# A two-layer graph network on one core: the first batch's preparation and the last batch's tail in a new order

## The chip, the cores and the metric

One core of a Trainium2 chip runs the whole program. The metric is the device time in microseconds (us), the median of several runs of the same program; lower is better. The profile is of one execution more, with its own time.

## What is computed

The input x has 32 batches of 256 x 512 values (channels by nodes). Each batch goes through two layers, each added to its input, after a layer norm and a ReLU:

```python
h = relu(layernorm(x))
q, k = wq . h, wk . h                        # one number per node
att = softmax(leaky_relu(q[None] + k[:, None]))
x = x + relu(adj @ (h @ att.T) + bm)
h = relu(layernorm(x))
z_l, z_g = h @ W_lang.T, h @ W_grav.T        # only z @ z.T of each is used
A_l = relu(cosine(z_l)), A_g = exp(-distance2(z_g) / 2)   # no diagonal, times adj
K = w * rows_to_one(A_l) + (1 - w) * rows_to_one(A_g)
x = x + (K @ (h @ W_V.T)) @ W_O.T
```

## The kernel before

Everything is fp32, and a product is made of three TensorE matmuls of rounded parts: each operand is split into a high part (ScalarE casts it, `high`, L580) and a low part (VectorE subtracts, `low`, L773). So each tile that TensorE makes goes to ScalarE, to VectorE and back.

The weights are prepared once, ahead of the batches. Of W_lang and W_grav the kernel needs the symmetric products U_l and U_g (`make_u`, L420, plain fp32 matmuls in four row blocks d, of 512, 384, 256 and 128 columns; `mask_u` keeps the upper half). Of W_V and W_O it needs their product M (`make_m`). The splits of wl, wg, wv and wo are staged in tiles that later belong to the batches.

The batches are pipelined by hand. The code of each engine is written out in order; the only ties between engines are semaphores. `turn(b)` does the second layer of batch b up to its Gram matrix (`project` with U_l and U_g, `half_gram`, `turn_over`), the attention of batch b+1 (`weighted`, `transpose_y`), the first product of batch b+2 (`adj_h`), and the end of batch b-1 (`transpose_k`, `mix`). Ahead of `turn(0)` a prologue does the attention of batch 0 and `adj_h` of batch 1; `last_turn` does batch 31 and the end of batch 30.

Two quantities must become a row that every partition sees: the k values with the maximum of q (`k_rows`), and the norms of the Gram matrix (`norm_row`). For both the kernel writes a small tile to DRAM and reads it back on all 128 partitions (`write_k`, `read_k`, `write_norms`, `read_norms`), all from the queue of SyncE (SP). ScalarE sorts the norms (`sort_norms`, L656), then VectorE makes the kernel matrices (`kernels`, L880) and K (`combine`, L927).

PSUM has eight banks, named in lists (`GT_BANK`, `U_BANK`, `M_BANK` and so on), and one bank serves several steps.

## Time and profile before

| | us |
|---|---|
| median of 3 runs (1124.71 to 1125.71) | 1125.7 |
| time of the profiled execution | 1123.14 |
| its span in the trace | 1121.4 |
| TensorE busy | 1087.6 |
| VectorE busy | 907.4 |
| ScalarE busy | 607.2 |
| first matmul of `turn(0)` starts | 60.46 |
| first matmul of `last_turn` starts | 1077.77 |

The table is read from left to right in the program: a prologue up to 60.46 us, 31 turns, and a last turn. TensorE is the busiest engine; what matters is where it stands idle or runs at a lower granted clock, since the trace says for each wait which instruction ended it.

### The profile page before, as it was taken

The numbers are of one execution on the slowest core, as the hardware profiler recorded it, in microseconds if no ns is written. First come the engines' busy times: TensorE is split into PE (matmuls) and PEld (weight loads), VectorE is DVE, ScalarE is ACT, GpSimd is POOL, SyncE is SP. The second block draws the span as 40 slices with busy tenths as digits, with TensorE's granted clock in tenths as the row PEclk, the third lists the DMA queues.
The fourth block names the chain that finished last, engine by engine and source line by source line (L and its number), as shares of the span: only waits on it lengthen the run. The fifth ranks groups of instructions, "written<-read, shape, count | busy, mean of one in ns | idle before, by whom it ended". The sixth has DMA issues, their size and how long they took to land.

```text
span 1121.4 us, 19305 instructions
## 1 busy us (share of the span) xinstructions
PE 1087.6 (97%) x7152; PEld 985.7 (88%) x7152; DVE 907.4 (81%) x2700; ACT 607.2 (54%) x1150; POOL 75.2 (7%) x139
## 2 busy tenths in 40 slices
PE   7899999999999999999999999999999999999995
PEld 5788999899998989999999999999999999889974
DVE  4767888888887898888889888888988887888764
ACT  3545555565645566555655655565555555565531
POOL 0000000000000000000000000000000000000000
PEclk9899999999999999999999999999999999999997
DMA  7001222012122102222210121122022222012101
GB/s 236 20 12 22 60 60 60 17 44 60 60 60 59 45 17 59 59 60 60 60 47 17 56 60 59 60 59 43 19 59 59 60 60 59 18 43 60 41 29 48
DMA packets 39277, 58.55 MB, mean 52 GB/s; under 512 B 12048, under 2 KB 12560, under 8 KB 39184
## 3 DMA queue, kind: packets, MB, share of 16 engines
q1 hardware_dynamic: 39184, 57.31, 18.5%
q8 instruction: 58, 0.95, 0.3%
q14 instruction: 35, 0.29, 0.1%
HBM read 40.37 MB, written 16.92 MB: 51 GB/s over the span
## 4 chain that ended last, share of the span: by engine, by line
PE 77%; DVE 10%; ACT 6%; DMA 5%; issue 1%; POOL 0%; SPq 0%; DVEq 0%; POOLq 0%
PE bank L312 19%; PE bank L314 19%; PE bank L313 18%; PE bank L335 5%; PE bank L336 5%; PE bank L337 5%; DMA k_rows<-k_scratch 3%; PE bank L345 2%; PE bank L355 2%; PE bank L384 2%; DMA k_scratch<-qk 1%; DVE stats L778 1%; ACT pw_hi L565 1%; PE bank L402 1%; ACT t_hi L580 1%
## 5 line engine op out<-in xcount | busy, mean ns | idle before, releaser
L335 PE MATMUL bank<-gt_hi,pw_hi 128*128 128x258 f32 x512 | 145.9, 285 | 6.8 <-DVE pw_lo L773 6.8
L337 PE MATMUL bank<-gt_hi,pw_lo 128*128 128x258 f32 x512 | 145.3, 284 | 0.0
L336 PE MATMUL bank<-gt_lo,pw_hi 128*128 128x258 f32 x512 | 145.2, 284 | 0.0
L773 DVE TENSOR_TENSOR t_lo<-bank,t_hi 128x512 fp32r<-128x512 f32 x128 | 88.1, 689 | 34.2 <-ACT t_hi L580 33.2
L580 ACT CAST v_hi<-bank 128x512 fp32r<-128x512 f32 x64 | 37.6, 587 | 143.8 <-PE bank L314 143.8
L569 ACT ACTIVATE yt<-bank,rinv_col 128x256 f32<-128x256 f32 x128 | 53.4, 471 | 110.3 <-DVE rinv_col L842 110.3
L335 PEld LDWEIGHTS bank<-gt_hi,pw_hi 128*128 128x128 f32 x512 | 97.6, 191 | 8.4 <-DVE t_lo L773 4.2
L312 PE MATMUL bank<-t_hi,h2t_hi 128*128 128x512 f32 x256 | 102.4, 400 | 2.1 <-DVE t_lo L773 2.1
L312 PE MATMUL bank<-m_hi,h2t_hi 128*128 128x512 f32 x256 | 103.5, 404 | 0.0
L538 ACT ACTIVATE h<-xt,shift,rstd 128x512 f32<-128x512 f32 x128 | 97.2, 810 | 11.4 <-DVE shift L803 10.3
L314 PE MATMUL bank<-m_hi,h2t_lo 128*128 128x512 f32 x256 | 101.1, 395 | 0.0
L313 PE MATMUL bank<-m_lo,h2t_hi 128*128 128x512 f32 x256 | 100.9, 394 | 0.0
L314 PE MATMUL bank<-t_hi,h2t_lo 128*128 128x512 f32 x256 | 100.3, 392 | 0.0
L313 PE MATMUL bank<-t_lo,h2t_hi 128*128 128x512 f32 x256 | 99.9, 390 | 0.0
L336 PEld LDWEIGHTS bank<-gt_lo,pw_hi 128*128 128x128 f32 x512 | 97.5, 190 | 0.0
L337 PEld LDWEIGHTS bank<-gt_hi,pw_lo 128*128 128x128 f32 x512 | 97.2, 190 | 0.0
L565 ACT CAST pw_hi<-pw 128x512 fp32r<-128x512 f32 x128 | 73.2, 620 | 39.3 <-DVE pw L833 39.3
L312 PE MATMUL bank<-h2t_hi,ul_hi 128*128 128x256 f32 x320 | 91.0, 285 | 1.8 <-DVE h2t_lo L773 1.8
L725 POOL TENSOR_TENSOR rstd<-var_eps,minus_half 128x2 f32<-128x2 f32 x64 | 44.1, 689 | 716.4 <-DVE var_eps L786 716.4
L314 PE MATMUL bank<-h2t_hi,ul_lo 128*128 128x256 f32 x320 | 91.0, 284 | 0.0
L313 PE MATMUL bank<-h2t_lo,ul_hi 128*128 128x256 f32 x320 | 90.6, 283 | 0.0
L312 PE MATMUL bank<-h2t_hi,ug_hi 128*128 128x256 f32 x320 | 90.3, 282 | 0.0
(146 smaller groups left out, 3065.4 us busy)
## 6 DMA issues: line engine op xcount, KB each, us to landing
xt<-in_x SPq DMA_DIRECT2D x32, 512.0 KB, 6.9
out_x<-result SPq DMA_DIRECT2D x31, 512.0 KB, 6.0
k_rows<-k_scratch SPq DMA_DIRECT2D x32, 320.0 KB, 3.9
stage_b<-norm_scratch SPq DMA_DIRECT2D x32, 256.0 KB, 5.0
stage_a<-in_wl SPq DMA_DIRECT2D x4, 256.0 KB, 3.7
stage_b<-in_wg SPq DMA_DIRECT2D x1, 1024.0 KB, 8.5
xt<-in_wv SPq DMA_DIRECT2D x1, 512.0 KB, 8.0
result<-in_wv SPq DMA_DIRECT2D x1, 512.0 KB, 8.3
```

The source lines that it names most:

```text
L312: nc.tensor.matmul(dst, lh, rh, start=(starts and n == 0), stop=False)
L313: nc.tensor.matmul(dst, lh, rl, start=False, stop=False)
L314: last = nc.tensor.matmul(dst, ll, rh, start=False, stop=(ends and n == len(pairs) - 1))
L335: nc.tensor.matmul(dst, pw_hi[:, j, ms], gt_hi[:, j, :], start=(j == 0), stop=False)
L336: nc.tensor.matmul(dst, pw_hi[:, j, ms], gt_lo[:, j, :], start=False, stop=False)
L337: last = nc.tensor.matmul(dst, pw_lo[:, j, ms], gt_hi[:, j, :], start=False, stop=(j == FT - 1))
L538: nc.scalar.activation(done[0][:, r, :], src[:, r, :], ACT.Relu, bias=shift[:, which, r:r + 1], scale=rstd[:, which, r:r + 1]).then_inc(do ...
L565: nc.scalar.copy(pw_hi[:, j, :], pw[:, j, :]).then_inc(s.pw_hi_done, 1)
L569: nc.scalar.activation(yt[:, m, :], bank[YT_BANK[m]][:, 0:C], ACT.Copy, scale=rinv_col[:, m:m + 1]).then_inc(s.yt_scaled, 1)
L580: nc.scalar.copy(dst, src).then_inc(done, 1)
L725: nc.gpsimd.tensor_tensor(dst, src, minus_half[:, :], ALU.pow).then_inc(done, 1)
L773: nc.vector.tensor_tensor(dst, src, f(hi), ALU.subtract).then_inc(done, 1)
```

## The change

**Loads.** x of batch 0 is issued after the first quarter of wl, then wcat, then the other three quarters, then x of batch 1, wg, the small tensors, wo, wv.

**U_l by quarters.** `make_u` waited for all of wl in its first block. Now `add_rows_to_ul(k)` adds what quarter k gives to all four blocks, in four banks. Quarter 3 follows `adj_h` of batch 0.

**The first rows.** Batch 0 doesn't go through DRAM. TensorE transposes a column that is broadcast over 128 columns against the identity (`row_of`), once for the maximum of q and four times for k + max q.

**The prologue's order.** `adj_h` of batch 1 moves ahead of M, U_g has banks of its own, and the splits of wo and wv are moved behind the attention of batch 0.

**The end.** In `last_turn` the U_g projections have other banks; `low_tg` comes ahead of `combine(e)`; the norms of the last batch become rows by four transposes (`rows_norms`) in place of the round over DRAM; the last K is transposed and split in two halves; the last result goes into h, so that it doesn't wait for the store of batch 30.

```diff
+            load_wl(0)
             load_x(FIRST)
             sp.dma_start(wcat[:, :, :], adj_wq_wk.rearrange("(r p) o -> p r o", p=P)).then_inc(s.weights_in, 16)
+            for k in range(1, FT):
+                load_wl(k)
+            load_x(batch(1))
...
-            write_k(FIRST)
-            read_k(FIRST)
             sp.wait_ge(s.wv_lo_done, FT)
...
-            write_norms(batch(B - 1))
-            read_norms(batch(B - 1))
             store(batch(B - 2))
...
+            def add_rows_to_ul(k):
+
+                pe.wait_ge(wl_in[k], 16)
+                for d in range(FT):
+                    part_of_u(0, stage_a, d, k)
+            def row_of(dst, col):
+
+                return nc.tensor.matmul(dst, col.broadcast_to((P, P)), ident[:, :], is_transpose=True,
+                                        start=True, stop=True)
...
+            add_rows_to_ul(0)
+            add_rows_to_ul(1)
+            add_rows_to_ul(2)
             pe.wait_ge(s.wcat_split, 2)
             adj_h(FIRST, range(FT))
+            add_rows_to_ul(3)
+            pe.wait_ge(s.ident_done, 1)
+            pe.wait_ge(s.gt_lo_done, FT)
+            row_q()
             pe.wait_ge(s.wg_in, 16)
+            make_ug(0, 0, FT // 2)
+            rows_r()
+            make_ug(0, FT // 2, FT)
+            make_ug(1)
+            pe.wait_ge(s.consts_done, 2)
+            pe.wait_ge(s.t_row_done, 1)
+            pe.wait_ge(s.u_lo_done, u_parts(0, 1))
             weighted(FIRST, (0, 1))
             weighted(FIRST, (2,))
             weighted(FIRST, (3,))
+            pe.wait_ge(s.u_lo_done, u_parts(1, 1))
+            adj_h(batch(1), range(FT), GT1_BANK)
+            transpose_y(FIRST)
+            make_ug(2)
+            make_ug(3)
             pe.wait_ge(s.wv_lo_done, FT)
             pe.wait_ge(s.wo_lo_done, FT)
+            pe.wait_ge(s.relu_done, RT)
             make_m(0)
-            transpose_y(FIRST)
             make_m(1)
+            pe.wait_ge(s.gt_lo_done, 2 * FT)
             make_m(2)
+            pe.wait_ge(s.u_lo_done, u_parts(1, FT - 1))
+            transpose_h2(FIRST)
             pe.wait_ge(s.m_lo_done, 2)
-            adj_h(after(FIRST, 1), range(FT))
-            pe.wait_ge(s.u_lo_done, u_parts(1, 3))
             make_m(3)
-            pe.wait_ge(s.gt_lo_done, FT + 2)
-            transpose_h2(FIRST)
...
                 turn_over(b)
+                pe.wait_ge(s.v_lo_done, RT * b.n)
+                values(b, 0)
+                rows_norms(b)
                 pe.wait_ge(s.kt_lo_done, b.n)
                 mix(e, 0)
                 mix(e, 1)
-                values(b, 0)
                 values(b, 1)
-                pe.wait_ge(s.added, RT * b.n)
-                transpose_k(b)
-                pe.wait_ge(s.kt_lo_done, B)
+                transpose_last_k(b)
                 pe.wait_ge(s.v_lo_done, RT * B)
-                mix(b, 0)
-                mix(b, 1)
+                mix_last(b, 0)
+                mix_last(b, 1)
```

**TensorE in the prologue.** Before, from the end of `adj_h` of batch 0 to the attention (`stage_b` holds wg, `gt` and `pw` are the attention's operands):

```order
L312 MATMUL bank<-wcat_hi,h_hi 128x258
L313 MATMUL bank<-wcat_lo,h_hi 128x258
L314 MATMUL bank<-wcat_hi,h_lo 128x258
L420 MATMUL bank<-stage_b 128x512 x4
L420 MATMUL bank<-stage_b 128x384 x4
L420 MATMUL bank<-stage_b 128x256 x4
L420 MATMUL bank<-stage_b 128x128 x4
L335 MATMUL bank<-gt_hi,pw_hi 128x258
```

The same place of the changed kernel (`stage_a` holds wl):

```order
L319 MATMUL bank<-wcat_hi,h_lo 128x258
L419 MATMUL bank<-stage_a 128x512
L419 MATMUL bank<-stage_a 128x384
L419 MATMUL bank<-stage_a 128x256
L419 MATMUL bank<-stage_a 128x128
L436 MATMUL bank<-ident,qk 128x128
L419 MATMUL bank<-stage_b 128x512 x2
L436 MATMUL bank<-ident,r_col 128x128 x4
L419 MATMUL bank<-stage_b 128x512 x2
L419 MATMUL bank<-stage_b 128x384 x4
L340 MATMUL bank<-gt_hi,pw_hi 128x258
```

The last quarter of U_l and five transposes now stand here, and half of U_g (the blocks of 256 and 128 columns) has gone behind the attention.

**VectorE in the last turn, first place.** Before, from the row coefficients of batch 30 to the Gram matrix of batch 31 (`t_lo` are low parts of the projections, `kl` is K, `kt_lo` the low part of its transpose, `stage_a` the Gram matrix):

```order
L914 RECIPROCAL deg_inv<-deg_guard 128x4
L916 TENSOR_TENSOR row_coef<-deg_inv,gate_coef 128x4
L923 TENSOR_SCALAR dist<-stage_b,row_coef 128x256 x2
L927 SCALAR_TENSOR_TENSOR kl<-kl,row_coef,dist 128x256 x2
L773 TENSOR_TENSOR t_lo<-bank,t_hi 128x2x256 x2
L773 TENSOR_TENSOR kt_lo<-bank,kt_hi 128x512
L860 TENSOR_TENSOR stage_a<-bank,stage_a 128x512 x2
```

In the changed kernel:

```order
L833 TENSOR_TENSOR t_lo<-bank,t_hi 128x2x256
L968 TENSOR_TENSOR deg<-row_sum,deg_scale 128x4
L971 TENSOR_SCALAR deg_guard<-deg 128x4
L974 RECIPROCAL deg_inv<-deg_guard 128x4
L976 TENSOR_TENSOR row_coef<-deg_inv,gate_coef 128x4
L833 TENSOR_TENSOR t_lo<-bank,t_hi 128x2x256
L983 TENSOR_SCALAR dist<-stage_b,row_coef 128x256 x2
L987 SCALAR_TENSOR_TENSOR kl<-kl,row_coef,dist 128x256 x2
L920 TENSOR_TENSOR stage_a<-bank,stage_a 128x512 x2
```

Both low parts of the U_g projections now stand ahead of K, and the Gram matrix ahead of `kt_lo`.

**VectorE in the last turn, second place.** Before, its last rows:

```order
L914 RECIPROCAL deg_inv<-deg_guard 128x4
L916 TENSOR_TENSOR row_coef<-deg_inv,gate_coef 128x4
L923 TENSOR_SCALAR dist<-stage_b,row_coef 128x256 x2
L927 SCALAR_TENSOR_TENSOR kl<-kl,row_coef,dist 128x256 x2
L773 TENSOR_TENSOR kt_lo<-bank,kt_hi 128x512
L941 TENSOR_TENSOR result<-bank,xt 128x512 x2
```

In the changed kernel:

```order
L976 TENSOR_TENSOR row_coef<-deg_inv,gate_coef 128x4
L983 TENSOR_SCALAR dist<-stage_b,row_coef 128x256 x2
L987 SCALAR_TENSOR_TENSOR kl<-kl,row_coef,dist 128x256 x2
L833 TENSOR_TENSOR v_lo<-bank,v_hi 128x512 x2
L833 TENSOR_TENSOR kt_lo<-bank,kt_hi 128x256 x2
L1001 TENSOR_TENSOR result<-bank,xt 128x512 x2
L1219 TENSOR_TENSOR h<-bank,xt 128x512 x2
```

The low parts of V and the two adds of batch 30 have moved in between K and the last adds, and `kt_lo` is made in two halves.

## Rows read from the trace of the kernel before

**Rows 1.** The page's first part: busy time of each engine.

```profile
PE 1087.6 (97%) x7152; PEld 985.7 (88%) x7152; DVE 907.4 (81%) x2700; ACT 607.2 (54%) x1150; POOL 75.2 (7%) x139
```

**Rows 2.** Stretches: the first turn, then most of the second; PEclk is the granted clock.

```profile
60.40:93.64 33.24, 31.21 (x204) 28.94 (x205) 21.54 (x59) 15.99 (x31) 3.06 (x5) 0.95 0.10 23
93.64:125.00 31.36, 31.36 (x216) 28.93 (x214) 26.59 (x81) 18.48 (x35) 2.07 (x3) 1.00 0.08 13
```

**Rows 3.** TensorE's waits, 0 to 94 us: total, times, longest.

```profile
PE bank L335 <- DVE pw_lo L773: 2.9, 1, 2.9
PE bank L312 <- DVE h2t_lo L773: 2.2, 2, 1.8
PE bank L312 <- DVE m_lo L773: 1.8, 1, 1.8
PE bank L312 <- DVE h_lo L773: 1.5, 1, 1.5
```

**Rows 4.** Timeline of the prologue: start, length, engine, line, idle time before.

```profile
0.80 1.80 SPq L252 DMA_DIRECT2D stage_a<-in_wl  x4
3.84 10.61 PE L420 MATMUL bank<-stage_a 128*128 128x512 f32 x32 [3.84 <-DMA stage_a<-in_wl]
...
9.04 1.29 DVE L778 BATCH_NORM_STATS2 stats<-xt 128x6 f32<-128x512 f32 x2 [8.02 <-DMA xt<-in_x]
...
9.84 1.28 ACT L608 ACT_TABLE_LOAD   x1 [9.84 <-DMA wcat<-in_adj_wq_wk]
...
11.90 1.52 ACT L538 ACTIVATE h<-xt,shift,rstd 128x512 f32<-128x512 f32 x2
...
15.97 0.36 PE L312 MATMUL bank<-wcat_hi,h_hi 128*128 128x258 f32 x1 [1.52 <-DVE h_lo L773]
...
60.46 0.36 PE L312 MATMUL bank<-h2t_hi,ul_hi 128*128 128x256 f32 x1 [1.81 <-DVE h2t_lo L773]
```

**Rows 5.** The four loads of wl, issue to landing.

```profile
DMA to landing us min/median/max: 3.0/3.7/4.8
```

**Rows 6.** Stretches by the output tile, columns as in rows 2 without POOL.

```profile
31.30:34.40 3.10, 3.10 (x15) 2.97 (x15) 0.53 (x3) 0.26 (x1) 0.50 0.01 3
...
51.80:55.00 3.20, 3.20 (x16) 3.16 (x15) 1.38 (x6) 1.13 (x4) 0.50 0.02 5
...
62.00:65.00 3.00, 3.00 (x16) 3.00 (x16) 0.32 (x1) 0.56 (x1) 0.50 0.00 0
...
1111.20:1116.40 5.20, 3.72 (x10) 2.89 (x11) 0.69 (x1) 0.58 (x1) 0.50 0.00 0
```

**Rows 7.** VectorE's timeline in the first turn.

```profile
61.88 0.39 DVE L822 TENSOR_REDUCE q_max<-k_rows 128x1 f32<-128x128 f32 x1 [1.57 <-DMA k_rows<-k_scratch]
...
68.12 2.49 DVE L773 TENSOR_TENSOR pw_lo<-pw,pw_hi 128x512 fp32r<-128x512 f32 x4
```

**Rows 8.** Timeline of the last turn, all engines.

```profile
1087.26 0.47 PE L312 MATMUL bank<-t_hi,h2t_hi 128*128 128x512 f32 x1 [2.14 <-DVE t_lo L773]
...
1096.82 0.69 POOL L725 TENSOR_TENSOR norms<-sq_guard,minus_half 128x2 f32<-128x2 f32 x1 [24.47 <-DVE sq_guard L874]
...
1105.17 0.69 DVE L880 SCALAR_TENSOR_TENSOR dist<-stage_a,stage_b 128x512 f32<-128x512 f32 x1 [0.31 <-ACT stage_b L656]
...
1110.25 0.87 DVE L927 SCALAR_TENSOR_TENSOR kl<-kl,row_coef,dist 128x256 f32<-128x256 f32 x2
...
1111.27 1.08 PE L402 MATMUL bank<-ident,kl 128*128 128x128 f32 x4 [7.75 <-DVE kl L927]
...
1113.76 0.80 PE L312 MATMUL bank<-v_hi,kt_hi 128*128 128x512 f32 x1 [1.40 <-DVE kt_lo L773]
...
1118.24 0.69 DVE L941 TENSOR_TENSOR result<-bank,xt 128x512 f32<-128x512 f32 x1 [0.75 <-PE bank L314]
```

**Rows 9.** Stores at the end: count, size, us from issue to landing.

```profile
out_x<-result SPq DMA_DIRECT2D x1, 512.0 KB, 5.1
out_x<-result SPq DMA_DIRECT2D x2, 256.0 KB, 2.0
```

319 lines of the change are left out of this document (180 added, 139 removed).

## The prediction, made before the changed kernel was run

> **What bounds the kernel now.** I read the page first: TensorE is busy 97% of the span [rows 1], so a faster VectorE or ScalarE buys nothing while TensorE runs without a gap. Then stretches by turn. The second turn has TensorE busy for 31.36 of 31.36 us at full clock; the first has 31.21 of 33.24 [rows 2]. The change leaves the turns between alone, so all it can move lies ahead of 93.6 us and behind 1077.8 us. Third, who ended TensorE's waits ahead of 94 us [rows 3]: in the prologue (up to the first matmul of the first turn at 60.46 [rows 4]) 1.5 us for the low part of h, 2.9 us for the low part of the attention weights, 1.8 us for that of M, and 2.2 us for the operand of the first turn, together 8.4. Last, the granted clock [rows 6]: it is 0.50, TensorE's lower level of 1.2 GHz, in three stretches of some 3.3 us up to 65 us, each soon after a wait of 1.8 to 2.9 us, and again over most of the last matmuls after a wait of 7.75 us [rows 8]. The wait of 1.5 us [rows 3] was followed by no such fall that I see in the spacing of its matmuls. A low stretch costs half its length, 1.65 us. So the prologue holds 8.4 us of waits and 2 x 1.65 = 3.3 us of lost clock, the first turn 1.65 us of lost clock and 2.0 us of another wait.
>
> **Part 1, loads.** The four quarters of wl (256 KB each, first issue at 0.80) land after 3.0 to 4.8 us [rows 4, 5], so the first at 3.84 (TensorE starts) and the fourth, which is issued near 2.2, near 7.0. x, behind 1 MB, lands at 9.04, and wcat, behind 1.5 MB, at 9.84 [rows 4]. I take the landing time to go by the bytes queued up to the end of a transfer: x, now up to 0.75 MB, lands near 5.9; wcat, up to 1 MB, near 7.0; quarters 1, 2 and 3 near 8.0, 9.0 and 9.8. ScalarE's table load still waits for wcat, then 1.28 us for the table, 0.6 for the cast, 0.7 for VectorE's low part of wcat, which now stands ahead of the shift, 0.2 for the shift: h starts at 9.85, not 11.90 [rows 4]. Of 3.1 us of earlier x, 2.05 arrive; wcat is late next. `adj_h` starts at 13.9 instead of 15.97.
>
> The Trainium skill (DMA: Bandwidth & Descriptors, Anatomy of one DMA) gives a transfer about 2.0 us fixed and its bytes at 436 GB/s, which for 1 MB from the first issue would put wcat at 5.2. By that rule h would start 1.8 us earlier than my sum has it. The trace's fourth quarter, at the same place in the queue, landed near 7.0, so the rule is too fast here, and I take the row.
>
> **Part 2, U_l by quarters.** The same 16 fp32 matmuls, 10.61 us with a start at low clock [rows 4]. Quarters 0 to 2 are done near 12.3, then TensorE waits 1.6 us for h (before 1.5), then `adj_h` until 16.9, quarter 3 until 19.0. Cost: the small waits for quarter 1, 0.2.
>
> **Part 3, first rows.** Five transposes. No row shows one of a broadcast column; the nearest, four of K, took 1.08 us at low clock [rows 8], so about 0.14 each at full clock: 0.7 us. Bounds: nothing, and twice that. What goes is the round over DRAM: the maximum of q is there near 19.7 instead of 26.6 (my reading of the timeline), since only a transpose lies between. VectorE then has parts of U_l ahead of the clamp, and two masks ahead of the weights. I reach the first low part of the weights at 24.9 and the fourth at 28.4. TensorE, with half of U_g and the transposes, arrives at 25.7, and waits 0.6 us inside the attention: the 2.9 us wait and the low clock behind it are gone.
>
> **Part 4, order up to the first turn.** Behind the attention (end 32.1) TensorE has `adj_h` of batch 1, the transposes, two small blocks of U_g, M, the transposes of h: 18.5 us. I followed ScalarE and VectorE through it: h of batch 1 is ready by 30.1, yt by 35.1, the splits of wo and wv by 38.1, relu by 38.5 as TensorE reaches M at 38.7; the h of the second layer is ready at 45.7, before M's third block ends at 47.0; `m_lo` at 47.5, before M's fourth begins at 48.0. The least cover is at M's start, 0.2 us. If it goes, each us late there is a us on the path. So both 1.8 us waits go, and M's fourth block hides the operand of the first turn.
>
> Sum by ledger: 60.46 - 8.4 waits - 3.3 clock + 0.7 transposes + 1.6 + 0.2 + 0.6 + 0.3 new waits (the last for the handover of q) = 52.2. Walking forward gives 50.8. The ledger leaves out two waits of under half a us and starts of groups, and the walk no doubt some. I take 51.2, so 9.3 us gained.
>
> **Part 5, the first turn.** Its maximum of q starts at 61.88, 1.4 us behind TensorE's start, and the low parts of the weights end at 70.6 [rows 7], when TensorE, slowed by the low clock, has just begun the attention. Now VectorE must first take M's last low part, after the fourth block: q's maximum starts again some 1.4 us behind TensorE. With no low clock the projections end 7.15 us after the turn's start, and the first low part is there 8.2 us after it: 1.65 gained, 1.05 given back as a new wait. The 2.0 us wait for h later in the turn stays. Start and first turn together: 9.9 us.
>
> **Part 6, the last turn.** TensorE waits 2.14 us for the low parts of the U_g projections, ahead of 1087.26 [rows 8]; they stood behind K of batch 30 and now stand ahead of it: 2.1 us gained. The norms are made by 1097.5 and used at 1105.17 [rows 8], 7.7 us for DRAM and the sort. Now they are ready at 1095.0 (2.1 earlier, and 0.4 since the Gram matrix doesn't stand behind kt_lo), the transposes follow V's first half at 1095.3, and VectorE starts at 1096.05: 9.1 us gained. From there to K 5.95 us as before, less 0.25 for one reordered pair: K at 1101.8 instead of 1111.1. From K to the first matmul of `mix` took 2.6 us; with two low parts of V ahead of the halves of kt I get 1.7. `mix` ran at low clock from 1113.76 to 1116.4 [rows 6, 8]; without an idle stretch of 7.75 us it doesn't: 1.3 us. The last add starts at 1106.6 instead of 1118.24 [rows 8], 11.6 us. Behind it, the last 256 KB take 2.0 us [rows 9], but the 512 KB of batch 30 are now issued only 2 us ahead, not 18: I add 0.3 us. 11.3 gained.
>
> **Sum.** 9.9 + 11.3 = 21.2. The profiled execution took 1123.14, which gives 1101.9; the median of the three runs is 2.56 above it, so 1104.5 for the median: the forecast is **1104.5 us**.
>
> **Rivals.**
> *A. Low clock at the first `adj_h`.* Its wait, 1.6 us, lies between the 1.5 us that cost nothing and the 1.8 us that cost a low stretch. If it falls, the chain to q is 1.65 us longer, and with the waits that follow from it up to 2.5: 1106.5. Against it stands only a tenth of a us. Chance 0.2.
> The Trainium skill (TensorE: Matmul & The Clock Gate, Part 4: PE-mode transpose) says that work in transpose mode doesn't bring the full clock as matmuls do. By that the transposes beside each wait would make a fall likelier, to the same 1106.5 or one stretch more, 1108.
>
> *B. The stores collide.* The 512 KB store took 5.1 us from its issue [rows 9]. If the two halves queue behind all of it, issue at 1105.1 gives 1110.2, then 1.3 us for the halves, 2 us over mine: 1106.5. Chance 0.08.
>
> *C. Loads as fast as the best stretch.* If wcat lands 1.5 us sooner, near 5.5 (the first 256 KB were at 3.84), h follows, and the prologue gains another 1.2: 1103.3. The page's rule of part 1 goes this way. Chance 0.07.
>
> *D. The change doesn't do what it says at the start.* VectorE, which I have busy almost without a gap from 18 to 46 us, falls 4 us behind, so TensorE waits before M and again before its turn, with low clock behind each wait: 4 + 2 x 1.65 - 0.5 = 7 us lost, 1111.5. For it: every cover is under a us. Against: before, VectorE had gaps of 1 to 4 us in the same stretch. Chance 0.08.
>
> *E. Slower.* The weight load of a broadcast column. It has no row; nine such loads stand on the path, five in the prologue and four in the last turn, with nothing beside them. From 21.2 / 9 = 2.4 us each, against 0.14 for a plain one, the gain is used up; at 3 us each it is 1130. Chance 0.03.
>
> My own case has what is left, 0.54, with 1101.5 to 1107.
>
> **Range and chances.** C's end and my own low bound give 1101; A, B and most of D are under 1110.5. That leaves out E, a part of D and a sum that is too careful by over 3.5 us. A measurement of this kernel tells 0.2% (2.3 us) from no change; every case but E is faster by over 1%: faster 0.96, same 0.01, slower 0.03.
>
> **What would show it.** Right: VectorE's first statistics near 5.9, `adj_h` at 13.9, the maximum of q near 19.5, the attention at 25.7, the first turn between 50 and 52.5, one wait of about 1 us for `pw_lo` in it, no stretch at 0.50 behind the start up to the last turn; behind the norms under 1.5 us to VectorE, K some 7 us behind the norms (before 13.6), the last `mix` at full clock. Wrong: a wait of over 1 us ahead of M or of the first turn, a 0.50 stretch near 14 us, single transposes over 1 us, the end more than 3 us behind the last add.

## The result and the profile after

The changed kernel took 1098.3 us (median of 4 runs, 1097.1 to 1100.34) beside 1125.2 us (4 runs, 1122.16 to 1125.71) for the kernel before on the same chip: ratio 0.977, 95% interval 0.974 to 0.979, so 26.9 us less. The forecast was 1104.5 us with a range from 1101.0 to 1110.5: right in sign, 6.2 us too high, and the time lies 2.7 us below the range. Two later measurements of the same pair gave 0.9784 and 0.9771.

Engine totals first, then the stretches; `PEclk` is the third number from the right. They are the first turn, the thirty turns between, and the last turn with the stores, cut at the first matmul of a turn.

The page of the changed kernel, first part:

```profile
PE 1080.8 (99%) x7161; PEld 979.9 (89%) x7161; DVE 907.0 (83%) x2702; ACT 605.2 (55%) x1150; POOL 75.2 (7%) x139
```

Stretches of the changed kernel:

```profile
49.73:82.84 33.11, 29.84 (x206) 27.35 (x205) 22.16 (x60) 16.42 (x32) 3.06 (x5) 1.00 0.08 18
...
82.84:1063.86 981.02, 978.74 (x6577) 894.93 (x6576) 830.01 (x2471) 552.71 (x1043) 67.12 (x118) 1.00 0.18 50
1063.86:1095.80 31.94, 27.10 (x153) 22.43 (x151) 21.48 (x69) 8.57 (x15) 0.69 (x1) 0.99 0.11 40
```

The same cut of the kernel before:

```profile
60.46:93.64 33.18, 31.21 (x204) 28.91 (x205) 21.54 (x59) 15.99 (x31) 3.06 (x5) 0.95 0.10 22
93.64:1077.77 984.13, 979.79 (x6578) 896.46 (x6577) 829.40 (x2471) 553.46 (x1043) 67.08 (x118) 1.00 0.18 50
1077.77:1121.40 43.63, 28.70 (x149) 23.51 (x147) 21.90 (x68) 9.53 (x15) 0.69 (x1) 0.87 0.12 37
```

Subtracting row from row: the first turn starts 60.46 - 49.73 = 10.73 us earlier (forecast 9.3), the first turn gains 0.07 (forecast 0.6), **the thirty turns between gain 3.11 (forecast nothing)**, and the end gains 11.69 (forecast 11.3). The sum is 25.60, which is the difference of the spans, 1121.4 and 1095.8; the forecast's sum was 21.2. The remaining 1.8 us of the miss is the offset: I added 2.56 us from profiled run to median, and it was 0.75 (1098.3 - 1097.55).

TensorE's waits in the changed kernel, 0 to 94 us (against [rows 3]):

```profile
PE bank L419 <- DMA stage_a<-in_wl: 4.0, 1, 4.0
PE bank L360 <- ACT h L597: 2.0, 1, 2.0
PE bank L340 <- DVE pw_lo L833: 1.9, 2, 1.3
```

The wait of 2.9 us for the weights' low part, both of 1.8 us, and the one for h's low part are gone; of the 1.9 us for `pw_lo`, 1.3 stand in the first turn (forecast 1.05) and 0.58 inside the first attention (forecast 0.6). The prologue of the changed kernel, against [rows 4]:

```profile
5.82 1.29 DVE L838 BATCH_NORM_STATS2 stats<-xt 128x6 f32<-128x512 f32 x2 [4.79 <-DMA xt<-in_x]
...
6.51 1.28 ACT L667 ACT_TABLE_LOAD   x1 [6.51 <-DMA wcat<-in_adj_wq_wk]
...
13.33 0.36 PE L317 MATMUL bank<-wcat_hi,h_hi 128*128 128x258 f32 x1
...
18.75 0.29 DVE L1006 TENSOR_REDUCE q_max<-bank 128x1 f32<-128x128 f32 x1 [0.47 <-PE bank L436]
...
20.27 0.60 PE L436 MATMUL bank<-ident,r_col 128*128 128x128 f32 x4
```

And the last turn, against [rows 8]:

```profile
1071.19 0.48 PE L317 MATMUL bank<-t_hi,h2t_hi 128*128 128x512 f32 x1
...
1080.21 0.69 POOL L785 TENSOR_TENSOR norms<-sq_guard,minus_half 128x2 f32<-128x2 f32 x1 [21.78 <-DVE sq_guard L934]
...
1081.13 0.60 PE L539 MATMUL bank<-ident,norms 128*128 128x128 f32 x4
1081.77 0.69 DVE L940 SCALAR_TENSOR_TENSOR dist<-stage_a,bank 128x512 f32<-128x512 f32 x1 [0.61 <-PE bank L539]
...
1086.79 0.87 DVE L987 SCALAR_TENSOR_TENSOR kl<-kl,row_coef,dist 128x256 f32<-128x256 f32 x2
...
1087.72 0.66 PE L549 MATMUL bank<-ident,kl 128*128 128x128 f32 x4 [0.39 <-DVE kl L987]
...
1089.34 0.47 PE L317 MATMUL bank<-v_hi,kt_hi 128*128 128x512 f32 x1 [0.96 <-DVE kt_lo L833]
...
1092.42 0.69 DVE L1219 TENSOR_TENSOR h<-bank,xt 128x512 f32<-128x512 f32 x1 [0.71 <-PE bank L319]
```

Four transposes of a broadcast column take 0.60 us together, in both places. From the norms to the distances it is 1.56 us (before 8.35), and the wait ahead of K's transposes is 0.39 us (before 7.75). Counted from the last turn's start, half_gram starts 7.33 us in (before 9.49), the distances 17.91 (27.40), K's last step 22.93 (32.48), the last add 28.56 (40.47).

The middle stayed open. TensorE's waits between 100 and 1050 us, kernel before, then changed kernel:

```profile
PE bank L335 <- DVE pw_lo L773: 3.9, 6, 1.1
```

```profile
PE bank L340 <- DVE pw_lo L833: 1.6, 3, 0.8
```

### The profile page after: what moved, and what is told of

Read it like the earlier page. It is cut to its first block and busy times, and to the rows that moved or that the text cites. A ratio compares the mean times of both kernels' runs of the same rounds, so it can differ in the third digit from the quotient of the medians.

```text
span 1095.8 us, 19318 instructions
## 1 busy us (share of the span) xinstructions
PE 1080.8 (99%) x7161; PEld 979.9 (89%) x7161; DVE 907.0 (83%) x2702; ACT 605.2 (55%) x1150; POOL 75.2 (7%) x139
## 5 line engine op out<-in xcount | busy, mean ns | idle before, releaser
L319 PE MATMUL bank<-h2t_hi,ug_lo 128*128 128x256 f32 x320 | 89.6, 280 | 0.0
L318 PE MATMUL bank<-h2t_lo,ug_hi 128*128 128x256 f32 x320 | 89.6, 280 | 0.0
```

The costliest lines, as they stand in the source:

```text
L318: nc.tensor.matmul(dst, lh, rl, start=False, stop=False)
L319: last = nc.tensor.matmul(dst, ll, rh, start=False, stop=(ends and n == len(pairs) - 1))
```

## The experiments

Turns are counted from 1, so the thirty between are turns 2 to 31. In all traces but k_late a turn that waits for nothing takes 32.63 us (32.64 with the old beginning) and turn 31 takes 30.72. "Over base" is the time from the second turn's start to the last's, less 29 x 32.635 + 30.72 = 977.1. All traces but k_late, where every turn is longer, cut that way (the last column is good to 0.05):

```
kernel           first turn at   first turn   middle   over base   last turn to end
before               60.46          33.18     984.13      7.0          43.63
before_again         58.92          33.26     981.11      4.0          45.61
end_only             59.68          33.15     981.79      4.7          31.78
before_k_first       58.08          34.78     978.19      1.1          44.65
after                49.73          33.11     981.02      3.9          31.94
after_again          49.32          33.10     978.08      0.9          31.90
after_third          49.99          33.10     981.00      3.9          31.91
start_only           49.17          33.12     979.90      2.8          43.71
loads_old            54.50          34.71     979.46      2.3          31.93
ul_whole             52.21          33.08     980.84      3.7          31.97
quarter2_late        53.32          33.10     978.71      1.6          31.87
norms_dram           49.65          33.12     981.61      4.5          39.22
tg_late              50.04          34.63     979.86      2.7          35.67
k_first              49.92          33.06     977.17      0.0          31.95
m3_late              47.80          32.13     979.61      2.5          31.96
fill_first           49.76          30.01     979.45      2.3          31.98
best                 50.96          29.99     978.46      1.3          31.89
shift_64             54.19          33.06     982.52      5.4          31.93
shift_128            60.18          34.65     984.09      7.0          31.98
```

### Is it the beginning, the end, or both together?

start_only takes the changed kernel's beginning with the old end; end_only the reverse.

```diff
-                kernels(b, s.norm_rows_done, 1, in_two(LAST_ROW_BANK))
+                kernels(b)
```

> The new beginning (order of loads, U in quarters, rows by transposes for the first element) with the old end. Theory 1 (the beginning is worth what its last wait gives up, and the 3.1 us that the thirty turns between lost are chance, since they hang on how soon single transfers of k_rows land): the second turn starts 10.8 us earlier than before (93.64 to 82.84 in the two traces), the middle differs from either trace by chance alone, so the time is 10.8 us below the kernel before, 1114.4 beside 1125.2, give or take 2. Theory 2 (the new beginning also shortens the turns between, by another order of transfers in the queues from the first turn on): 13.9 us below, 1111.3, and the stretch from the second turn's start to the last turn's is 981 us and not 984.

> The old beginning with the new end (last norms by transposes, free banks for the last projections, stores split). Theory 1 (the end is worth 11.7 us, from the start of the last turn to the end of the span 43.63 before and 31.94 after): 11.7 us below the kernel before, 1113.5 beside 1125.2, give or take 2, with the middle at 981 to 984 us by chance. Theory 2 (the gain of the middle belongs to the change, but to the end's new banks and buffers): 14.8 us below, 1110.4, with the middle at 981 us. If the gain in the middle is neither here nor with the new beginning alone, the two kernels' gains add up to 22.5 and not 26.9.

start_only took 1109.89 us and end_only 1108.81, beside 1121.91: ratios 0.9904 (0.9889 to 0.9918) and 0.9887 (0.9873 to 0.9902), which is 10.8 and 12.7 us. In the traces the first turn starts at 49.17 and the end takes 31.78, so both parts work alone. Together 23.5 us, against 24.2 to 26.1 by the three ratios of the whole: no clear remainder. The middle lost 2.8 us in one and 4.7 in the other: no verdict yet.

The two unaltered kernels once more:

> The changed kernel once more, unaltered, beside the kernel before on the same chip and with five rounds. Theory 1 (the thirty turns between last the same in both kernels, some 980 to 982 us, and the 984.13 in the one trace of before was chance): the gain is what start and end alone gave, 11.4 and 12.7 us by their two ratios, and by the traces 10.8 and 11.7: 22.5 to 24.1 us, a ratio of 0.979 to 0.980. Theory 2 (the two parts together also shorten the turns between): the ratio of the first measurement, 0.977, or 26 us, and the middle again 1 us or more under that of either part alone (979.9 and 981.8 us).

> The kernel before once more, unaltered, for a second trace of its thirty turns between. Theory 1 (chance): from the start of the second turn to that of the last 979.5 to 982 us instead of 984.13, with waits for the low part of the attention weights of some 1 to 2 us in all instead of 3.9; the second turn again starts at about 93 us and the last lasts 43.6 us to the end. Theory 2 (the old beginning or end costs 3 us in the turns between): 984 us again, with some 4 us of waits. The ratio is 1.000 within 0.002.

Ratio 0.9784 (0.9768 to 0.9799), 24.2 us, for the one and 1.0005 (0.9993 to 1.0018) for the other. The middle of the kernel before is now 981.11, 3 us shorter, and that of the changed one 978.08, also 3 us shorter. So a trace's middle scatters by 3 us, but the distance of some 3 us came back: "chance alone" was not the whole answer.

### The beginning

loads_old restores the order of the loads:

```diff
-            load_wl(0)
+            for k in range(FT):
+                sp.dma_start(stage_a[:, k, :], wl[k * P:(k + 1) * P, :]).then_inc(wl_in[k], 16)
             load_x(FIRST)
```

> The changed kernel with the loads of the kernel before in their order: U_l's four blocks ahead of x and the adjacency's weights. Theory 1 (the order of loads is what lets adj_h start early, and it passes on in full): x's statistics start at about 9.0 instead of 5.8, h is done at about 12, adj_h starts at about 15.9 instead of 13.3, and the first turn 2.6 later: 1100.9 beside 1098.3. Theory 2 (a wait further on, for the transposed maxima, U's or M's low halves, takes up the delay): under 1 us. Theory 3 (the order doesn't matter, since 16 rings of the queue share the bandwidth): no change, with x's statistics at about 6.

It took 1101.28 us, ratio 0.9821 (0.9807 to 0.9835), against 0.9774 for the changed kernel (mean of its three): 5 us more, not 2.6. In the traces the first turn starts 4.5 to 5.2 us later. `adj_h` starts at 15.89, as expected, 2.56 us later than in my trace of the changed kernel. But the quarters of U are then done, TensorE waits 4.18 us, the clock falls for 3.4 us, which costs half of that, 1.7, and a wait of 0.5 us for the column of q comes behind:

```profile
15.89 0.36 PE L316 MATMUL bank<-wcat_hi,h_hi 128*128 128x258 f32 x1 [4.18 <-DVE h_lo L832]
...
16.00:19.00 3.00, 3.00 (x17) 3.00 (x18) 0.00 (x0) 0.75 (x2) 0.00 (x0) 0.62 1.06 382
...
82.00:85.00 3.00, 3.00 (x10) 2.44 (x9) 1.38 (x2) 1.02 (x2) 0.00 (x0) 0.51 0.36 109
```

The last row is the first turn's: it fell there too, behind the 2.0 us wait for h.

ul_whole makes U_l whole ahead of `adj_h`:

```diff
-            add_rows_to_ul(0)
-            add_rows_to_ul(1)
-            add_rows_to_ul(2)
+            for d in range(FT):
+                for k in range(FT):
+                    if d == 0:
+                        pe.wait_ge(wl_in[k], 16)
+                    part_of_u(0, stage_a, d, k)
             pe.wait_ge(s.wcat_split, 2)
             adj_h(FIRST, range(FT))
-            add_rows_to_ul(3)
```

> The changed kernel with U_l made whole, all four quarters of its contraction, ahead of adj_h; the loads keep the new order. Theory 1 (only work moved from ahead of adj_h to behind it counts, and TensorE is busy from 4 us on): the fourth quarter's matmuls, some 2.4 us, move ahead of adj_h, which starts at about 15.8 instead of 13.3; the maxima and adjacency come 2.4 later, and the first wait behind (inside the attention, 0.6 in the trace, and the work between that covers it) decides: since the same work stands ahead of the first turn in all, a cost of 0 to 2.5 us; I expect 0.5, because the waits behind adj_h were short. Theory 2 (the maxima's chain has no slack): 2.4 us slower, as waits behind the attention.

1100.92 us, ratio 0.9819 (0.9804 to 0.9833), 5.0 us over the changed kernel's mean ratio of 0.9774. My 0.5 us was wrong: the first turn starts at 52.21, 2.2 to 2.9 later than in the three traces of the changed kernel. The rest of the 5.0 is not seen in this trace, which is of the fastest of its four executions (1099.84 us). The work is the same, but it doesn't cover the same waits: 1.71 us until the second quarter's load is in, and 1.14 us for the column of q, which `add_rows_to_ul(3)` hid.

quarter2_late is the test of rival A:

```diff
-            add_rows_to_ul(2)
             pe.wait_ge(s.wcat_split, 2)
             adj_h(FIRST, range(FT))
+            add_rows_to_ul(2)
```

> The changed kernel with the third quarter of U_l behind the first adj_h instead of ahead of it, so that TensorE runs out of work before h is there: it has two quarters, 16 fp32 matmuls, some 5.5 us of them from 4.0 on, and then waits about 2 us. This is the test of the forecast's rival A (a low clock at the first adj_h). Theory 1 (an idle stretch of TensorE of about 2 us there is followed by a stretch of some 3.3 us at 0.50): adj_h starts a little before 13.0 and shows 0.50; the adj_h matmuls take twice their time (3 us becomes 5), and the maxima of q come 1 to 1.7 us later; in the time of the kernel 1 to 2.5 us slower than the changed kernel. Theory 2 (the clock stays, since the wait is short and fp32 work stands ahead of it): adj_h starts 0.4 us earlier and the time is the same within 1 us.

1098.18 us beside 1095.3 of the unaltered changed kernel on the same chip. Theory 1, and dearer than I wrote: the wait was 3.3 us, not 2, and the moved quarter's own matmuls, 2.2 us, now stand uncovered too. With half of a fall of 3.4 us that makes 3.9, and the first turn starts 4.0 us later than in after_again.

```profile
13.23 0.36 PE L317 MATMUL bank<-wcat_hi,h_hi 128*128 128x258 f32 x1 [3.33 <-DVE h_lo L833]
...
13.50:16.50 3.00, 3.00 (x18) 3.00 (x17) 2.08 (x9) 0.74 (x2) 0.69 (x1) 0.59 1.02 389
```

So an idle stretch at that place does bring the lower level, 1.2 GHz, at 3.3 and 4.2 us. In seven other traces of the new beginning a wait of 0.8 to 1.6 us stands there (1.6 in after_third, 1.5 in k_first, 1.4 in m3_late), and none shows less than 1.00 from there up to 24 us. A wait of 2 us at that place, rival A's neighbourhood, was not made.

### The end

norms_dram takes the last norms over DRAM again; tg_late moves the low halves of the last U_g projections back behind K's mixing.

```diff
+            write_norms(batch(B - 1))
+            read_norms(batch(B - 1))
             store(batch(B - 2))
...
-                rows_norms(b)
...
-                kernels(b, s.norm_rows_done, 1, in_two(LAST_ROW_BANK))
+                kernels(b)
```

> The changed kernel with the last element's norms taken through DRAM and sorted by GpSimd, as before, all else of the new end kept. Theory 1 (the round is the main part of the end's gain, priced in the forecast at 7.7 us before against about 1.0 for the transposes; what is saved beside it is the move of the low parts and the stores): 5 to 6.7 us slower than the changed kernel plus the low clock that follows the long wait, 1.3: about 7 us, 1105; the wait of TensorE ahead of the last mix grows from under 1 us to 6 or 7, and a stretch at 0.50 follows it. Theory 2 (the round is partly hidden beside the projections of V, as the new order gives TensorE work there): under 4 us.

1104.69 us beside 1095.3, ratio 0.9866 (0.9849 to 0.9883). (ScalarE sorts the norms, not GpSimd as I wrote.) From the last turn's start to the end it takes 39.22 us instead of 31.9, 7.3 more, as Theory 1 has it; another 3.5 us of the difference between the two traces stand in the middle. The wait of 6.24 us and the low clock are there:

```profile
1093.83 1.11 PE L551 MATMUL bank<-ident,kl 128*128 128x128 f32 x4 [6.24 <-DVE kl L989]
...
1094.00:1099.00 5.00, 4.41 (x12) 3.35 (x13) 3.54 (x7) 0.74 (x2) 0.00 (x0) 0.50 0.21 80
```

```diff
-                low_tg(b, 0, LAST_TG_BANK)
                 row_coefs(e)
-                low_tg(b, 1, LAST_TG_BANK)
                 combine(e)
+                low_tg(b, 0, LAST_TG_BANK)
+                low_tg(b, 1, LAST_TG_BANK)
```

> The changed kernel with one part of the new end undone: the low halves of the last U_g projections stand behind the mixing of K of the element before on VectorE, as they did, not ahead of it. Theory 1 (the wait of 2.14 us that the forecast read off ahead of half_gram is all they cost): a wait of 2.1 us for the low half comes back in the last turn, the end takes 34.1 us instead of 31.9 from the last turn's start, 2.1 us slower. Theory 2 (also a stretch at 0.50 follows that wait, as in the second trace of the kernel before, where the end took 45.6 us and not 43.6): 3.5 to 4 us slower in some executions. Theory 3 (the delay is taken up by the norms' new way): under 0.5.

1101.19 us, ratio 0.9825 (0.9808 to 0.9843). The end takes 35.67 us, 3.8 more: Theory 2.

```profile
1074.18 0.77 PE L317 MATMUL bank<-t_hi,h2t_hi 128*128 128x512 f32 x1 [2.45 <-DVE t_lo L833]
...
1074.00:1077.00 3.00, 2.82 (x7) 2.30 (x8) 0.63 (x2) 0.00 (x0) 0.00 (x0) 0.50 0.00 0
```

The kernel before has this choice too. In my trace its wait of 2.14 us [rows 8] was followed by full clock; in before_again one of 2.18 us was followed by this, and the end took 45.61 us instead of 43.63:

```profile
1082.75 0.47 PE L312 MATMUL bank<-t_hi,h2t_hi 128*128 128x512 f32 x1 [2.18 <-DVE t_lo L773]
...
1082.00:1088.00 6.00, 5.25 (x16) 4.23 (x17) 1.20 (x2) 0.59 (x1) 0.00 (x0) 0.72 0.00 0
```

It goes the other way in the same trace. The wait of 2.9 us ahead of the first attention, which in my trace had a low stretch behind it [rows 3, 6], was there and was followed by full clock, and so was the one of 1.78 us that ends at 50.34:

```profile
30.67 0.36 PE L335 MATMUL bank<-gt_hi,pw_hi 128*128 128x258 f32 x1 [2.94 <-DVE pw_lo L773]
...
31.00:34.50 3.50, 3.29 (x26) 2.93 (x25) 3.08 (x8) 2.09 (x6) 0.00 (x0) 1.00 0.01 2
```

So the prediction's low stretches in the prologue are not a fixed part of the kernel before.

### The turns between

A late k_rows comes into the picture through VectorE: it waits for the rows of k ahead of `q_max`, and TensorE for `pw_lo`. Two orders of SyncE's transfers, k_first and then k_late:

```diff
                     write_k(a)
+                    read_k(a)
                 write_norms(b)
-                if norm0:
-                    read_k(a)
                 read_norms(b)
```

```diff
                 write_norms(b)
+                read_norms(b)
                 if norm0:
                     read_k(a)
-                read_norms(b)
```

> The changed kernel with one order of transfers turned round in every turn: SyncE reads k_rows back right behind the writing of k, ahead of the writing of the norms. In nine traces every turn of the thirty between takes 32.63 us or more, and what lies over it (0.9 to 4.5 us in all with the new beginning, 4.0 to 7.0 with the old) stands in single turns that wait for the low part of the attention weights, behind a late k_rows. Theory 1 (k_rows is late because its read stands behind the issues for the norms, each 0.43 us and at times 1.6): without those ahead of it the sum over the base falls under 0.5 us in every trace, and the kernel is 1 to 2 us faster than the changed one. Theory 2 (what is late is the transfer itself, or the write of k ahead of it, wherever it stands in the queue): excess as before, no difference.

> The changed kernel with SyncE's read of k_rows moved behind that of the norms in every turn, some 2 us later: the slack of the chain from k_rows to the attention weights. Theory 1 (the chain has 1.8 to 2 us of slack, which a late transfer uses up, as the single longer turns of the trace suggest): most turns now wait up to 1 us for pw_lo, or more where the norms are late, so 15 to 60 us slower over 31 turns. Theory 2 (the slack is larger and something else lengthens those turns): under 3 us slower.

k_first: 1093.85 us, ratio 0.9763 (0.9748 to 0.9779), and every one of the thirty turns at its base, 0.0 us over. Against the changed kernel's mean ratio of 0.9774 that is 1.2 us, less than the intervals resolve; the trace is the evidence here. k_late: 1168.18 us, ratio 1.043. Its turns take 34.1 to 35.6 us from the third on:

```profile
PE bank L340 <- DVE pw_lo L833: 29.5, 27, 1.1
PE bank L317 <- DVE v_lo L833: 25.6, 26, 1.3
```

The cost of some 73 us lies above my 15 to 60. Two things were off. The slack is about 0.9 us at the median of the changed kernel's turns, not 1.8 to 2: its k_rows lands 0.6 to 0.9 us ahead of a turn's start, and a turn is longer once it lands some 0.2 us or more behind it. And moving the read made the rows some 3.5 us later, not 2: it is issued 1.6 us later and then takes 5.7 us to land instead of 3.8 (medians), so it lands 2.8 us behind the turn's start. Read first, TensorE never waits for it.

The same edit in the kernel before, and the changed kernel a third time:

> The kernel before with one edit, the same that took every turn of the changed kernel to 32.63 us: k_rows read back right behind the writing of k, ahead of the norms' transfers. Theory 1 (the 4 to 7 us over the base in the old kernel's thirty turns are waits behind a late k_rows, as in the changed kernel, and only their number differs): all turns at 32.64, the stretch from the second turn's start to the last turn's 977.2 us, and the time 4 us (3 to 6) under the kernel before. Theory 2 (the old kernel has another loss of its own in those turns): some 2 us stay.

> The changed kernel a third time, unaltered, beside the others, for the spread of the stretch between second and last turn: so far 981.02 and 978.08 us, that of the kernel before 984.13 and 981.11. Theory 1 (jitter of single transfers, alike in both kernels): anywhere in 978 to 982. Theory 2 (the new beginning makes it shorter on average by some 2 us): 978 to 980.5, with the ratio to the kernel before again at 0.977 to 0.979, under the 0.980 that start and end give by their traces.

before_k_first: 1118.27 us beside 1122.95, ratio 0.9953 (0.9939 to 0.9967), 5.3 us less; over base 1.1 instead of 4.0 to 7.0, of which 0.7 stand in one turn, 29. after_third: 1097.61, ratio 0.9771 (0.9758 to 0.9785), over base 3.9, so Theory 2's bound of 980.5 fell. The old kernel's loss in the middle is the same kind of wait, only more of it. Why more?

Here is a turn of the changed kernel that lost 1.08 us (it starts at 966.42): SyncE's issues, VectorE's and TensorE's waits, then the transfers of 960 to 964 us with what each took from issue to landing.

```profile
960.02 0.33 SPq L237 DMA_DIRECT2D k_scratch<-qk  x1
961.41 0.33 SPq L246 DMA_DIRECT2D norm_scratch<-norms  x1
963.31 0.32 SPq L241 DMA_DIRECT2D k_rows<-k_scratch  x1
...
967.69 0.41 DVE L882 TENSOR_REDUCE q_max<-k_rows 128x1 f32<-128x128 f32 x1 [2.56 <-DMA k_rows<-k_scratch]
...
974.47 0.36 PE L340 MATMUL bank<-gt_hi,pw_hi 128*128 128x258 f32 x1 [0.84 <-DVE pw_lo L833]
...
q8 instruction: 1, 0.02, 1.9%
...
k_scratch<-qk SPq DMA_DIRECT2D x1, 2.5 KB, 3.3
```

And a turn that lost nothing:

```profile
404.40 0.33 SPq L237 DMA_DIRECT2D k_scratch<-qk  x1
405.79 0.33 SPq L246 DMA_DIRECT2D norm_scratch<-norms  x1
406.17 0.43 SPq L241 DMA_DIRECT2D k_rows<-k_scratch  x1
```

The write of 2.5 KB, which elsewhere is over in time for k_rows to be issued 1.77 us behind it, landed after 3.3 us, and k_rows was issued 3.29 us behind. In that window the queue q8, kind instruction, moved one transfer. The page gives it 58 in both kernels:

```profile
q8 instruction: 58, 0.95, 0.4%
```

The q8 transfers can be set against the turns' starts. One that falls 5 to 7 us ahead of a turn (turn 10 of the kernel before: 4.9 to 5.0) falls on the write of k. Which turns that is doesn't change from run to run (from the third turn on): 5, 9, 10, 14, 19, 24, 28 and 29 in both traces of the kernel before, 5, 10, 14, 19, 24 and 29 in all three of the changed one and in start_only (end_only: those and 28). In the kernel before, 6.2 of 7.0 and 3.5 of 4.0 us over base stand in turns with an instruction transfer (q8, or q14, which has 35) within 7 us ahead of them; in the changed one 3.5 of 3.9. Turns 9, 11 and 28 cost the kernel before 0.45 + 1.25 + 0.50 = 2.2 us in one trace and 0.58 + 0.54 + 0.28 = 1.4 in the other, and the changed one 0 to 0.1: there the transfers come at other points of those turns. Turn 11's is of q14, the other two are of q8.

q14 costs in another way. Ahead of turns 8, 18 and 31 of the changed kernel, as of 8, 11, 21 and 31 of the one before, its transfer (8 KB) comes at 4.5 to 5.0 us, together with the issue of k_rows. Turn 8 of my trace of the changed kernel lost 0.79 us. The write of k had landed in 1.4 us, but SyncE's issue of the read took 1.94 us instead of 0.33 to 0.43, and k_rows landed 5.8 us after its start:

```profile
274.24 1.94 SPq L241 DMA_DIRECT2D k_rows<-k_scratch  x1
...
k_rows<-k_scratch SPq DMA_DIRECT2D x1, 320.0 KB, 5.8
```

All traces but k_late, turns 3 to 31, give 551 such round trips. 124 writes had a q8 transfer beside them: they landed in 2.5 to 4.1 us (two in 1.4). Of the 427 others 316 landed in 1.4 to 1.45 and none took over 2.9. 71 turns lost more than 0.25 us: 56 with q8 on the write, 14 with a q14 transfer at the issue of the read (which took 1.5 to 2.0 us in them), one with neither. In all 71 k_rows had landed 0.4 us or more after the turn's first matmul, and the loss was that time less 0.11 to 0.21 us; where it landed before 0.24 us, no turn lost more than 0.17. So the time at which k_rows lands settles what a turn loses, and in k_first, where six writes still take 2.8 to 3.2 us, it lands before the turn's start each time.

Moving TensorE's program moves the places of q8:

```diff
+            for _ in range(128):
+                pe.wait_ge(s.ident_done, 1)
             add_rows_to_ul(0)
```

(256 of them in shift_128.)

> The changed kernel with TensorE's program shifted by 64 instructions: 128 waits for a semaphore that is long up, ahead of its first matmul, where it is idle anyway; no work is changed. What is tested: in the traces nearly all of the time over 32.63 us a turn stands in turns ahead of which a transfer of queue q8 (kind instruction, 58 of them, 0.95 MB) falls on the writing of k, 5 to 7 us ahead of the turn's start. In three traces of the changed kernel these are the turns ahead of number 5, 10, 14, 19, 24 and 29, each time; in two of the kernel before those and 9 and 28. Theory 1 (q8 brings TensorE's own program, so its place within the turns is set by how many instructions stand ahead; 64 of some 445 a turn move each transfer 4.7 us earlier): those six turns are freed, the transfers that fell 1.4 to 2.0 us (and one that fell 0.3 us) ahead of a turn now fall on the writing of k, which is number 11, 15 and perhaps 20. The excess from the second turn's start to the last's is then 0.5 to 2 us instead of 0.95 to 3.9, and turns 10, 14, 19, 24 and 29 are at 32.63 to 32.75. Theory 2 (the coincidence has nothing to do with the longer turns): the same turns are longer as before.

> As the other, with 256 such waits, which shift TensorE's program by 128 instructions. The waits may themselves delay its first matmul by some us, so what counts is the stretch from the second turn's start to the last's. Theory 1: each q8 transfer comes 9.4 us earlier than in the changed kernel; those that fell 28 to 31 us ahead of a turn's start now fall 5 to 8 us ahead of the one before, which are number 3, 7, 12, 16, 17, 21, 22, 25, 26 and 30: ten late writings of k instead of six, an excess of 4 to 6 us instead of 0.95 to 3.9, and it stands in those turns, while 5, 10, 14, 19, 24 and 29 are at 32.63 to 32.75. Theory 2: the same turns as before are longer, and the excess stays.

The time itself is no measure (1105.2 and 1112.74 us, since the waits delay the first matmul to 8.5 and 15.4 us). The places: in both, turns 5, 10, 14, 19, 24 and 29, the six of the changed kernel, are freed (each within 0.1 us of base). The transfers now fall on the write of k ahead of turns 6, 11, 15, 16, 20, 25 and 30 in shift_64, of 3, 7, 12, 17, 21, 22, 26 and 31 in shift_128, and the losses stand there:

```
shift_64    turn 11: 1.25   30: 0.86   8: 0.48   16: 0.47   25: 0.37   6: 0.15   31: 1.45
shift_128   turn  8: 2.89   22: 1.82   17: 0.39   3: 0.35   13: 0.25   21: 0.12   31: 0.72
```

Ahead of turn 22 in shift_128 (and alike ahead of turn 11 in shift_64, where the write took 3.8 us):

```profile
q8 instruction: 1, 0.02, 1.5%
...
k_scratch<-qk SPq DMA_DIRECT2D x1, 2.5 KB, 4.1
```

So Theory 1 holds in its main point: the place of q8's transfers is TensorE's program, and their loss goes with it. q14's stay where they were, ahead of turns 8, 18 and 31, so they are not of TensorE's program. My count didn't: I expected three such turns and 0.5 to 2 us, found seven and 5.4 us; expected ten and 4 to 6, found eight and 7.0. I had moved every transfer by an average of 4.7 us, but it is TensorE's pace at that point of the turn which counts. The largest loss of each, turn 31 in shift_64 and turn 8 in shift_128, has a q14 transfer 4 to 5 us ahead, and the issue of k_rows took 1.8 and 2.0 us there. Why q14's cost still swings from 0 to 2.9 us at much the same issue time is open.

### What the waits left over are worth

m3_late puts M's fourth block into the first turn, ahead of the wait for h. That block is computed there from buffers already written over, so this kernel's M, and all output from it, is not the reference's; only the order and amount of work are.

```diff
-            make_m(3)
...
+                if not finish:
+                    pe.wait_ge(s.relu_done, RT * (c.n + 1))
+                    pe.wait_ge(s.m_lo_done, FT - 1)
+                    make_m(FT - 1)
                 if norm0:
                     pe.wait_ge(s.gt_lo_done, FT * a.n + 2)
                 transpose_h2(c)
```

> The changed kernel with the last block of M moved out of the stretch ahead of the first turn and into the first turn, where TensorE waits 2.0 us for h of the second layer. Theory 1 (the 2.0 us are idle time that any work that is ready can fill, and the first turn starts some 2.4 us earlier): the wait for h L597 is gone or under 0.3 us, the second turn starts 2 us earlier, 80.5 instead of 82.4, and the time is 2 us lower. Theory 2 (VectorE and ScalarE are late with M's low part and the values then wait for it, as the projections of the turn need it): no gain, with a new wait of 1 to 2 us for m_lo or v.

1093.27 us, ratio 0.9756 (0.9741 to 0.977). The wait for h is 0.6 us, the second turn starts at 79.93, some 2.5 us earlier: Theory 1.

fill_first reaches the same with the right M: the second half of the values, which needs nothing late, goes ahead of the transposes. best adds the order of k_first.

```diff
+                if not finish:
+                    pe.wait_ge(s.gt_lo_done, FT * a.n + 3)
+                    values(b, 1)
                 if norm0:
                     pe.wait_ge(s.gt_lo_done, FT * a.n + 2)
                 transpose_h2(c)
...
-            low_m(3)
...
                 low_p(c, 0, FT)
+                if not finish:
+                    low_m(3)
```

> A version meant to beat both kernels: the changed kernel with (1) k_rows read back ahead of the norms' transfers in each turn, as in the run that did this alone; (2) in the first turn the second half of the values, which is ready, ahead of the transposes of the second layer's h, for which TensorE waits 2.0 us; (3) M's last low part on VectorE behind the low parts of the attention weights in the first turn, not ahead of the maxima. Theory 1 (the waits are all that TensorE lost there): 32.63 us in each of the turns between, the wait for h down from 2.0 to 0.3 and that for pw_lo from 1.3 to 0.6, so 1.7 + 0.7 = 2.4 us under the run with (1) alone, 1091.5. Theory 2 (the first turn's end is bound by the statistics of the second layer, whatever stands ahead of them, and the next turn waits instead for h2t): as with (1) alone, within 0.5.

> The changed kernel with the last two edits of that version alone (the values' second half ahead of the transposes in the first turn, M's last low part behind the attention weights' low parts), the order of SyncE's transfers as it was. Theory 1: the second turn starts 2.4 us earlier, at about 80.0 instead of 82.4 to 82.8; single turns between still have up to 1 us over 32.63. Theory 2 (a new wait for h2t_lo in the second turn): second turn's start as before.

best: **1092.84 us**, ratio 0.9728 (0.9715 to 0.9742), against 1097.61 of the changed kernel on the same chip; fill_first 1093.44, ratio 0.9738 (0.9725 to 0.9751). Theory 1 holds for fill_first, whose second turn starts at 79.77; best went the same way and ended 1.3 us above the expected 1091.5. Its 0.6 us over fill_first lie within the intervals, so what the order of k_first adds here is not resolved by time. First and second turn of best:

```profile
50.96:80.95 29.99, 29.64 (x205) 27.27 (x204) 19.40 (x56) 15.84 (x31) 2.35 (x4) 1.00 0.04 12
80.95:114.84 33.89, 32.89 (x221) 29.94 (x220) 28.93 (x86) 19.16 (x36) 2.46 (x5) 1.00 0.11 19
```

The first turn loses both waits (29.99 instead of 33.10, 3.1 us), and the second gets one of 1.0 us for `pw_lo` back (33.89 instead of 32.63 to 32.72). The first turn now ends with the values' first half, and ScalarE starts both high parts only behind it (`v_hi`), so VectorE gets them late: it stands idle 1.94 us for `v_hi` and takes the maximum of q only behind that, 1.43 us into the turn, where the changed kernel had it done before the turn's start:

```profile
81.77 0.69 DVE L835 TENSOR_TENSOR v_lo<-bank,v_hi 128x512 fp32r<-128x512 f32 x1 [1.94 <-ACT v_hi L641]
82.38 0.37 DVE L884 TENSOR_REDUCE q_max<-k_rows 128x1 f32<-128x128 f32 x1
```

Net 1.9 us.

## Why the forecast missed

**"The change leaves the turns between alone, so all it can move lies ahead of 93.6 us and behind 1077.8 us"**: this step failed, and with it 3.1 of the 4.4 us by which the sum was short; with it right, the forecast would have been 1101.4 and the measured time still 3.1 below it. No line of a turn changed. But the turns have waits of their own behind a late k_rows (3.9 us in my trace; I saw that the second turn had none and read no further), and where they come is set by which turns' writes of k meet a transfer of TensorE's program, and which issues of the read meet one of q14. The change put 9 more matmuls into TensorE's program (7152 and 7161) and some waits out of it, and of eight such turns six were left; the largest single loss that went, turn 11's 1.25 us, was q14's, whose transfer came 1.7 us ahead of that turn instead of 4.8. Which engine's program q14 brings, no run shows. Runs showed the loss leave with the order of two transfers (k_first, before_k_first) and move with the program (shift_64, shift_128). How much of the 3.1 us is that: over base the changed beginning averages 2.9 us (the nine traces with it and SyncE's old order in the turns, apart from the two shifts and from m3_late and fill_first, whose turns differ), the old one 5.2 (three traces), so some 2.3. That is an estimate: single traces scatter by 3, and the two groups overlap (0.9 to 4.5 and 4.0 to 7.0). The rest I take for scatter. The Trainium skill (Runtime: NRT & Kernel Launch, Instruction fetch mechanics) says that an engine's program comes in blocks of 16 KiB by a queue of its own, at a cost that is mostly hidden. The 58 transfers of 0.95 MB agree with the block, and TensorE is indeed not seen to wait for one; what isn't hidden is what a block does to a small write beside it.

**The offset of 2.56 us.** The second failure, 1.8 us. I carried the distance between one execution and the median from one kernel to the other. It is 0.75 in the changed one. Both kernels have waits that are followed by a low stretch in part of their executions, and the median holds more of them than my trace did. In the old kernel one comes behind the 2.18 us wait in the last turn (before_again), 2.0 us that my trace didn't have; the change removes the wait, and so that too. In the changed kernel it is the 2.0 us wait in the first turn: the two executions at a granted clock of 1.000 took 1097.55 and 1097.1 us, those at 0.998 1100.34 and 1099.06. How much of the old kernel's 2.56 each wait makes is not shown.

**Start, 10.73 for 9.3.** The number compares two single executions. The old kernel's first turn starts at 60.46 in one trace and at 58.92 in the other, where two of the three low stretches that the sum built on are missing; the changed one's at 49.73, 49.32 and 49.99. By means the gain is 10.0 us. My 51.2 was 1.5 us too late beside the new mean of 49.7, and the 60.46 that it was taken from lies 0.8 above the old mean of 59.7; the two errors partly cancel, so that the 9.3 came as near as it did is partly luck. The attention of batch 0 started at 24.71 for 25.7. The landings were estimated well, slightly late (x 5.82 for 5.9, the adjacency's weights 6.51 for 7.0). The Trainium skill's figures for a transfer (DMA: Bandwidth & Descriptors, Anatomy of one DMA), which that section fits for transfers issued by GpSimd and not by SyncE, give an estimate of 5.2 for the latter; the traces lie nearer to the row (6.07 to 6.77 in the three of the changed kernel). `adj_h` started at 13.33 for 13.9. The wait of 1.6 us ahead of it didn't come in the profiled execution, but did in after_third (1.59), with the first turn at 49.99: it cost next to nothing, since TensorE had started 0.6 us sooner. The covers I feared (0.2 us ahead of M) all held. Of my two counts, 52.2 and 50.8, the lower was nearer, and both were too high.

**First turn, 0.07 for 0.6.** The new wait for `pw_lo` is 1.30 for 1.05, and the turn takes 33.11 where my two terms give 33.18 - 0.6 = 32.6. The attention in it starts 8.51 us behind the turn's start, where it started 8.70 behind before: without the low stretch the projections end 1.5 us earlier, not 1.65, and 1.30 are given back. Of the 0.2 left another 0.1 is gone by the turn's end; where, I didn't follow.

**End, 11.69 for 11.3.** By steps: the low parts 2.16 for 2.1; VectorE starts 9.49 us earlier for 9.1; K's last step 9.55 us for 9.3; the last add 11.91 us for 11.6; the stores' tail 0.22 us longer for 0.3. The DRAM round alone, with the clock behind it, is 7.3 (norms_dram) and the low parts 3.8 with their stretch of low clock (tg_late).

**The rivals.** None of them goes as low as the measured time; the range had left out, by its own words, a sum too careful by over 3.5 us, and that is what came. A: the fall at `adj_h` didn't come at 0.8 to 1.6 us of waiting and does at 3.3 (quarter2_late). Its line between 1.5 and 1.8 us was too sharp: 1.78 us in before_again was followed by full clock. B: the halves landed 2.4 us behind their issue beside the 512 KB, no collision. C went the right way, by 0.5 us at the landing and not 1.5. D and E: no sign; four transposes of a broadcast column take 0.60 us, the four plain ones of K 0.66.

## What to carry to other kernels

A long stretch that "isn't touched" still holds waits that depend on where things fall: sum them over the whole stretch before writing zero, and compare turn lengths, since the shortest turn is the base and the rest is to be had. A small write that another transfer waits for belongs at the head of its queue, with its reader right behind it; here that was worth 5.3 us in the old kernel for two lines (in the changed one 1.2 us by the ratios, which their intervals don't resolve). And work moved ahead of a wait is worth only the wait it covers: ask both what it covered before and what stands uncovered now.
